# Sums spread by two rounded products, and the first self attention moved in among the context units

## The edit

The tile `rsum_diag` becomes twice as wide and of type F32R: VectorE rounds the reciprocal sums, takes what the rounding left, and puts both parts on diagonals in one operation over 512 columns. TensorE spreads them by two F32R products with a rounded copy of the ones, which GpSimd makes once, into the same place in PSUM. `cross_scaled` is cut out of `cross_quantised`, and in the last group it stands ahead of `row_sums`. In the opening the turning of the first queries and keys, the first self scores, their maximum, exponentials, sums and division move ahead of the last three context units of group 1 on every engine; the first values' product and the split of group 1's own weights move too. The statistics of group 1's queries and keys read PSUM and stand ahead of `row_sums` in group 0.

```diff
...
         sT, pT = sb("sT", [P, TT, 2 * P]), [sb(f"pT{i}", [P, UNIT, 2 * P]) for i in range(2)]
-        diag, rsum_rows = sb("rsum_diag", [P, HPG, P]), sb("rsum_rows", [P, HPG * P])
+        diag, rsum_rows = sb("rsum_diag", [P, 2 * HPG, P], F32R), sb("rsum_rows", [P, HPG * P])
+        smx_parts, ones_r = sb("smx_parts", [P, 2 * HPG], F32R), sb("ones_r", [P, P], F32R)
         ys, es, yx, ex = (sb(n, [P, 2 * P], BF16) for n in ("y_self", "e_self", "y_cross", "e_cross"))
...
         small = lambda *use: order.append((use, 4))
-        for use in (("X", 0, 0), ("X", 0, 1), ("HT",), ("X", 0, 2), ("P", 0), ("XT", 0, 0), ("X", 1, 0), ("XT", 0, 1), ("X", 1, 1), ("QK", 0), ("X", 1, 2)):
+        for use in (("X", 0, 0), ("X", 0, 1), ("HT",), ("X", 0, 2), ("P", 0), ("XT", 0, 0), ("X", 1, 0), ("QK", 0), ("XT", 0, 1), ("X", 1, 1), ("X", 1, 2)):
             big(*use)
-        small("X", 0, 3), small("V", 0), small("X", 1, 3)
+        small("X", 0, 3), small("SS", 0), small("V", 0), small("X", 1, 3)
         for g in range(GROUPS):
...
                 big("T", g - 1, 2), small("T", g - 1, 3)
-            big("C", g, 0, 0), small("SS", g)
+            big("C", g, 0, 0)
+            if g:
+                small("SS", g)
...
             def qk_centred(f):
+                if f == 1:
+                    pool.wait_ge(s["qk_copied"], f)
                 rows = qk_raw[:, f % 2]
...
+            def self_normed(g):
+                pool.wait_ge(s["rsum_self"], g + 1)
+                pool.tensor_tensor(carrier[:], sms[:, 0:1], sms[:, 0:1], ALU.mult)
+                for n in range(HPG):
+                    last = pool.tensor_scalar(probs_s[:, n], probs_s[:, n], sms[:, n:n + 1], 1.0, ALU.mult, ALU.mult)
+                last.then_inc(s["norm_self"], 1)
+
             def output_weights_low(g):
...
             pool.memset(ssq[:], 1.0).then_inc(s["memsets"], 1)
+            pool.tensor_copy(ones_r[:], const["ones"][:]).then_inc(s["memsets"], 1)
             layernorm_root(pool, nm, LN_ABC, mv, rstd, const)
...
             first_value_weights()
+            pool.wait_ge(s["x_normed"], 2)
+            low_group(pool, wb, 1, "own")
+            self_normed(0)
             x_roots(1, 0)
-            low_group(pool, wb, 1, "own")
+            x_roots(1, 1)
             for g in range(GROUPS):
                 f, more, project = g + 1, g + 1 < GROUPS, 0 < g < GROUPS - 1
-                pool.wait_ge(s["rsum_self"], g + 1)
-                pool.tensor_tensor(carrier[:], sms[:, 0:1], sms[:, 0:1], ALU.mult)
-                for n in range(HPG):
-                    last = pool.tensor_scalar(probs_s[:, n], probs_s[:, n], sms[:, n:n + 1], 1.0, ALU.mult, ALU.mult)
-                last.then_inc(s["norm_self"], 1)
-                if g == 0:
-                    x_roots(1, 1)
                 if g:
+                    self_normed(g)
                     output_weights_low(g - 1)
...
                 ps = at("P", f)
+                if f == 1:
+                    act.wait_ge(s["qk_stat"], 3)
                 pair_of = ps[:, 1].rearrange("p (t j d) -> p j t d", t=TT, j=2)
...
             high_group(act, wb, 1, "ctx")
+            sl.wait_full(act, "P", 0)
+            high_group(act, wb, 1, "own")
             x_turned(0, 0)
             x_drained(1, 0)
+            qk_turned(0)
             x_turned(0, 1)
+            self_exp(0)
             x_drained(1, 1)
-            qk_turned(0)
+            x_drained(1, 2)
             first_values_copied()
-            high_group(act, wb, 1, "own")
-            x_drained(1, 2)
             x_drained(1, 3)
...
                     ternary_clipped(FF_WEIGHTS - 1)
-                self_exp(g)
+                if g:
+                    self_exp(g)
                 cross_exp(g, 0)
...
             def inputs_stats(f):
-                dve.wait_ge(s["qk_copied"], f)
+                if f == 1:
+                    sl.wait_full(dve, "P", f)
+                    rows = [at("P", f)[:, 0, n * P:(n + 1) * P] for n in range(4)] + [qk_raw[:, 1, n] for n in range(4, 6)]
+                else:
+                    dve.wait_ge(s["qk_copied"], f)
+                    rows = [qk_raw[:, f % 2, n] for n in range(6)]
                 for n in range(6):
-                    last = dve.bn_stats(qk_stats[:, n], qk_raw[:, f % 2, n])
+                    last = dve.bn_stats(qk_stats[:, n], rows[n])
                 last.then_inc(s["qk_stat"], 1)
...
                 dve.reciprocal(smx[:], smx[:]).then_inc(s["rsum_cross"], 1)
-                dve.wait_ge(s["rsum_cross"], g + 1)
-                dve.tensor_tensor(diag[:], ident[:].unsqueeze(1).broadcast_to([P, HPG, P]), smx[:].unsqueeze(2).broadcast_to([P, HPG, P]), ALU.mult).then_inc(s["diag_ready"], 1)
+                dve.wait_ge(s["rsum_cross"], 3 * g + 1)
+                dve.tensor_copy(smx_parts[:, 0:HPG], smx[:]).then_inc(s["rsum_cross"], 1)
+                dve.wait_ge(s["rsum_cross"], 3 * g + 2)
+                dve.tensor_tensor(smx_parts[:, HPG:], smx[:], smx_parts[:, 0:HPG].bitcast(F32), ALU.subtract).then_inc(s["rsum_cross"], 1)
+                dve.wait_ge(s["rsum_cross"], 3 * g + 3)
+                dve.tensor_tensor(diag[:], ident[:].unsqueeze(1).broadcast_to([P, 2 * HPG, P]), smx_parts[:].bitcast(F32).unsqueeze(2).broadcast_to([P, 2 * HPG, P]), ALU.mult).then_inc(s["diag_ready"], 1)
...
-            def cross_quantised(g):
+            def cross_scaled(g):
                 sl.wait_full(dve, "OX", g)
...
                 sl.release(last, "OX", g)
+
+            def cross_quantised(g):
                 sl.wait_out(dve, "OX", g)
...
             x_normed(0, 1)
+            x_stats(1, 0)
+            self_max(0)
+            x_split(0, 1)
+            qk_split(0)
+            self_sum(0)
             round_fp8_halfway(dve, y_all[:, 1], e_all[:, 1], s["rounded_v"], 0)
             round_fp8_finish(dve, y_all[:, 1], e_all[:, 1], wide_all[:, 1], xq_all[:, 1], s["rounded_v"], 0)
-            x_stats(1, 0)
-            x_split(0, 1)
             x_stats(1, 1)
-            qk_split(0)
             own_tokens(1, x_res, picked, x_own[:, 0])
             x_stats(1, 2)
+            x_normed(1, 0)
             x_stats(1, 3)
...
                 f, more, project = g + 1, g + 1 < GROUPS, 0 < g < GROUPS - 1
-                self_max(g)
+                if g:
+                    self_max(g)
                 row_max(g, 0, 0)
...
                 row_max_joined(g, 0)
-                self_sum(g)
+                if g:
+                    self_sum(g)
                 row_max(g, 1, 0)
                 if g == 0:
-                    x_normed(1, 0)
                     x_normed(1, 1)
...
                 row_max_joined(g, 1)
+                if g:
+                    cross_scaled(g - 1)
                 if not more:
...
                     cross_quantised(g - 1)
+                if g == 0:
+                    inputs_stats(f)
                 if more:
...
                     self_halfway(g)
-                if more:
+                if more and g:
                     inputs_stats(f)
...
             output_added(GROUPS - 2)
+            cross_scaled(GROUPS - 1)
             cross_quantised(GROUPS - 1)
...
                 pe.wait_ge(s["diag_ready"], g + 1)
-                pe.matmul(at("OX", g)[:, 0, 2 * P:], const["ones"][:], flat(diag), start=True, stop=True).then_inc(s["rows_ready"], 1)
+                if g == 0:
+                    pe.wait_ge(s["memsets"], 2)
+                pe.matmul(at("OX", g)[:, 0, 2 * P:], ones_r[:], flat(diag)[:, 0:2 * P], start=True, stop=False)
+                pe.matmul(at("OX", g)[:, 0, 2 * P:], ones_r[:], flat(diag)[:, 2 * P:], start=False, stop=True).then_inc(s["rows_ready"], 1)
...
             x_projected(1, 0)
+            qk_turned(0)
             x_turned(0, 1)
+            self_scores(0)
             x_projected(1, 1)
-            qk_turned(0)
+            x_projected(1, 2)
             first_values()
-            x_projected(1, 2)
             x_projected(1, 3)
...
                     probs_turned(0, 3)
-                if g == 0:
-                    self_scores(g)
                 scores(g, 0, 0)
...
```

## The program it belongs to

```python
def _gqa(q, k, v):
    scores = jnp.einsum('bsghd,btgd->bghst', q, k) * scale
    p = jax.nn.softmax(scores, axis=-1)
    return jnp.einsum('bghst,btgd->bsghd', p, v)
...
core = _gqa(q, k, v).reshape(b, s, nh * d)          # self: 256 keys
kvx = jnp.einsum('bsi,oi->bso', cond, w_kv_x)       # context: 1601 rows
kx = _ln(kx.reshape(b, sc, g, d), kxln_w, kxln_b)
xout = _gqa(qx, kx, vx).reshape(b, s, nh * d)       # cross: 1601 keys
catq = _div_clamp_fp8(jnp.concatenate([core, xout], axis=-1), proj_smooth)
return jnp.einsum('bsi,oi->bso', catq, wproj) * (proj_in_scale * proj_w_scale)
```

## Where the time went without the edit

| | |
|---|---|
| time, median of 3 runs | 418.28 us (417.37 to 418.99) |
| the profiled execution | 417.26 us |
| its span, slowest core (core 3) | 415.5 us |
| TensorE busy, whole span | 373.3 us (90%) |
| VectorE, ScalarE, GpSimd busy | 268.4, 250.4, 226.7 us (65%, 60%, 55%) |
| TensorE busy in 140 to 150, 160 to 170, 170 to 180 us | 7.34, 7.66, 7.24 us of 10 |
| TensorE busy in 190 to 200, 200 to 210 us | 10.00, 10.00 us of 10 |
| granted TensorE clock, mean of core 3 | 0.980 |

### Profiler output for the unedited kernel

One profiled execution on the slowest core, in us unless ns is written; L12 is line 12 of the kernel. 1 busy time (PEld: TensorE's weight loads), 2 busy tenths in 40 slices (PEclk: granted clock), 3 DMA queues, 4 the chain that ended last, 5 costly groups with the idle time before them and its releaser, 6 DMA issues. The chain is left out here.

```text
span 415.5 us, 6902 instructions; the slowest of 8 cores (409.9 to 415.5 us)
## 1 busy us (share of the span) xinstructions
PE 373.3 (90%) x2594; PEld 346.5 (83%) x2594; DVE 268.4 (65%) x587; ACT 250.4 (60%) x449; POOL 226.7 (55%) x213
## 2 busy tenths in 40 slices
PE   1998899999778777789999999999999999997894
PEld 1988788998678676689999999999989999987773
DVE  2175767778567877667657757668568466563554
ACT  3436355363315536677687787696897887676132
POOL 2444839677425425677756656567577575552130
PEclk9999999999899889998999999999999999999998
DMA  7740470701004022002402403301041201001000
GB/s 201 247 162 0 129 275 8 254 1 52 0 2 168 2 101 91 11 2 84 170 1 81 174 0 116 139 2 53 21 183 50 98 31 53 2 5 47 0 2 13
DMA packets 7520, 31.47 MB, mean 76 GB/s; under 512 B 2112, under 2 KB 2368, under 8 KB 5184
## 3 DMA queue, kind: packets, MB, share of 16 engines
q1 hardware_dynamic: 7488, 31.04, 21.6%
HBM read 30.90 MB, written 0.13 MB: 75 GB/s over the span
## 5 line engine op out<-in xcount | busy, mean ns | idle before, releaser
L139 PE MATMUL b_slot<-wb_hi,ctx_features_hi 128*128 128x256 f32 (+1 forms) x208 | 62.8, 302 | 1.0 <-PEq L162 1.0
L140 PE MATMUL b_slot<-wb_lo,ctx_features_hi 128*128 128x256 f32 (+1 forms) x208 | 59.5, 286 | 0.0
L141 PE MATMUL b_slot<-wb_hi,ctx_features_lo 128*128 128x256 f32 (+1 forms) x208 | 59.2, 284 | 0.0
L1562 PE MATMUL b_slot<-pT,vx 128*128 128x256 f32 (+1 forms) x208 | 50.1, 379 | 0.0
L744 POOL TENSOR_TENSOR wb_lo<-wb_raw,wb_hi 128x512 fp32r<-128x512 f32 (+1 forms) x16 | 39.3, 2462 | 16.5 <-ACT wb_hi L738 8.0
L931 POOL TENSOR_TENSOR rx<-ssq,neg_half 128x8 f32<-128x8 f32 (+1 forms) x16 | 23.5, 1471 | 36.3 <-DVE ssq L1200 36.3
L1562 PEld LDWEIGHTS b_slot<-pT,vx 128*128 128x128 f32 (+1 forms) x208 | 38.1, 190 | 3.8
L1274 DVE TENSOR_REDUCE mxp<-b_slot 128x1 f32<-128x800 f32 (+1 forms) x32 | 31.0, 986 | 15.6 <-PE b_slot L141 15.5
L139 PEld LDWEIGHTS b_slot<-wb_hi,ctx_features_hi 128*128 128x128 f32 (+1 forms) x208 | 39.5, 190 | 1.5 <-issue 1.2
L1074 ACT ACTIVATE probs_cross<-b_slot,mxx 128x800 f32<-128x800 f32 (+1 forms) x32 | 29.4, 925 | 18.1 <-DVE mxx L1278 17.7
L140 PEld LDWEIGHTS b_slot<-wb_lo,ctx_features_hi 128*128 128x128 f32 (+1 forms) x208 | 39.3, 189 | 0.6
(11 more groups left out here) (319 smaller groups left out, 1147.9 us busy)
## 6 DMA issues: line engine op xcount, KB each, us to landing
wb_raw<-dram_w_group SPq DMA_DIRECT2D x8, 1024.0 KB, 9.1
vg_raw<-dram_abc_vg SPq DMA_DIRECT2D x4, 1024.0 KB, 7.4
wp_raw<-dram_w_proj SPq DMA_DIRECT2D x8, 512.0 KB, 4.3
sqk_raw<-dram_abc_sqk SPq DMA_DIRECT2D x3, 768.0 KB, 6.0
wo_raw<-dram_abc_wo SPq DMA_DIRECT2D x4, 512.0 KB, 4.9
ff_raw<-dram_w_gate SPq DMA_DIRECT2D x2, 1024.0 KB, 6.9
ff_raw<-dram_w_up SPq DMA_DIRECT2D x2, 1024.0 KB, 7.1
ff_raw<-dram_w_down SPq DMA_DIRECT2D x2, 1024.0 KB, 6.7
```

The lines of the kernel that those rows point to most:

```text
L139: pe.matmul(out, lh, rh, start=first, stop=False, **kw)
L140: pe.matmul(out, lh, rl, start=False, stop=False, **kw)
L141: return pe.matmul(out, ll, rh, start=False, stop=last, **kw)
L1562: last = pe.matmul(at("OX", g)[:, 0, 0:2 * P], vx[g % 2][0:r, t], pT[m % 2][0:r, i], start=t == 0, stop=t == CT - 1)
```

## On the chip

Faster: a run takes 1.7% less time than it did.

The changed kernel takes 411.2 us (median, 410.62 to 412.21), the kernel before 418.55 us beside it. The ratio is 0.983, 95% interval 0.980 to 0.986, which is 5.8 to 8.4 us. The profiled execution took 410.69 us, and its slowest core, core 6, has a span of 408.9 us against 415.5 us.

What follows compares the result with a forecast made beforehand. The prediction took TensorE to set stage two's time, waiting only in the opening. From 418.3 us it took 1.5 us for the product and 3.2 us net for the opening, giving 413.6 us, range 411.4 to 416.4.

Steps and rivals of the forecast that it cites:

- The opening, 3.2 us forecast: Opening of stage two, 140 to 184 us: reordering frees 5.0 us of TensorE's waits, less 1.8 us for new ones.
- four waits that shrink or go and two that come: Opening: divided probabilities 1.5 us, small bank 1.5, group 1's norming 0.7, second keys 1.3; two new waits cost 1.8.
- The three waits that were to go: Opening: waits for divided probabilities (1.5 us), the shared small bank (1.5 us) and group 1's normed queries and keys (0.7 us).
- the 1.3 counted: Opening: turning the first queries fills about half of the 2.7 us wait ahead of L1494, 1.3 us.
- The new waits, counted at 1.8 us: Opening: last context unit waits for first values to leave the small bank, fourth score unit for first exponentials; 1.8 us.
- The product, 1.5 us forecast: Spread of the sums: two F32R products for two fp32 passes save about 0.19 us in each of eight groups.
- stay hidden: Spread of the sums: VectorE's extra work, an estimated 0.7 us a group, was expected not to delay TensorE.
- the slack of one full group, 1.4 us near 288 us: Group near 288 us: the diagonal was ready 1.4 us before TensorE came to it, the ground for expecting hidden work.
- Its opening sentence: Stage two: TensorE sets the time and from 190 us on has no idle time worth naming.
- The range: Whole kernel: 411.4 to 416.4 us around a predicted 413.6 us; faster by over 0.5% given 0.84.
- The other side, 423.7 us: Opening loses 2 us, later diagonal costs 0.7 us in seven groups, 1.5 us saved; slower by over 0.5% given 0.04.

## Looking back

### Why the prediction was right in direction and short of the size

The main cause is the new order of the opening. With the old product put back the kernel took 411.99 us, against 418.51 us before; with the late statistics put back as well, so that the early self attention is left, 412.72 us, and with the early statistics alone 415.34 us, both against 418.16 us before. The first two also read the cross output early in the last group, which is worth 0.46 us there. TensorE's list had stood behind the softmax of the first self scores, behind the shared small bank, and behind rows that VectorE and GpSimd normed late; moved ahead, the same work fits into time in which TensorE has context units to do. The rest is time lost at a lower clock. As (1 - clock) x span, an estimate, the slowest core lost 8.2 us over 16 runs of the kernel before and 7.0 us over the four of the changed one. The new product has little part in it: on top of the new opening it is worth 0.4 us by the lengths of the sections and 0.8 us by the medians, which the intervals don't separate from nothing, and alone it makes the kernel 1.2 us slower (419.75 us).

Core 6 can be followed through both traces; its spans are 415.2 and 408.9 us. From the first context product to the end of the second stage it took 6.8 us less. Of that, 2.4 us are ahead of the first scores, 3.1 us between the first and the second group's scores, 1.2 us in six groups at 0.2 us, and 0.1 us in the last. Of the 2.4 us about 2.0 are the clock, since this section took 37.1 us with the stretch of half clock and 35.1 us with the wait filled by products that compute nothing.

**The opening, 3.2 us forecast.** The net gain was forecast from four waits that shrink or go and two that come; it was right in kind and rather low. By the lowest of eight cores, which leaves out most of what the clock costs, the opening is 4.0 us shorter: 0.9 us from the first context product to the first scores (35.1 to 34.2) and 3.1 us from these to the scores of the second group (22.33 to 19.25). With the old product put back the two are 1.0 and 3.4 us, 4.4 us in all. The three waits that were to go, for the divided probabilities, the small bank and group 1's normed rows, did go. On core 6 the 2.7 us ahead of the second keys became 1.1 us, with 0.7 us ahead of the turned queries, so 0.9 us came back of the 1.3 counted. The new waits, counted at 1.8 us, are 1.9 us: 1.1 for the copy of the first values, 0.8 for the first exponentials. Not counted were the wait for the rounded keys (1.5 us), which the early statistics take away (0.7 us are left with them alone, none in the changed kernel), the one ahead of the turning of group 1's keys (0.9 us), which the early self attention takes away, and the wait for the diagonal, which came (1.4 us instead of 0.2).

**The product, 1.5 us forecast.** The two rounded products were to save 0.19 us in each of eight groups, and the 0.7 us that VectorE needs more were to stay hidden. Here the step that failed is that they stay hidden. The size of the saving was right, 0.2 us in each of the six full groups. The 0.7 us was right as well: from the start of the reciprocal to the end of the diagonal VectorE takes 1.29 us instead of 0.62 in group 0. It is hidden in the full groups: in the kernel before the diagonal was ready 1.46 to 2.19 us before TensorE's spread in groups 1 to 6, and 0.8 to 1.5 us are left of that. It is not hidden in the first group, where that slack was 0.05 us, nor in the last, where it was 0.57 us. With the new opening TensorE stands and waits there, 1.4 us with the new diagonal against 0.7 with the old one in group 0, and 1.5 against 0.8 us in the last. Waits of core 6, 350 to 392 us, in the kernel before, in the changed one, and in it with the old product put back:

```profile
PE b_slot L1553 <- DVE y_cross L1300: 1.2, 1, 1.2
...
PE b_slot L1590 <- DVE rsum_diag L1313: 1.5, 1, 1.5
...
PE b_slot L1582 <- DVE rsum_diag L1307: 0.8, 1, 0.8
```

The sections around them are 0.33 us (19.25 against 18.92) and 0.46 us (26.0 against 25.55, lowest of eight cores) longer. What is left of 1.2 us is 0.4. The forecast took the slack of one full group, 1.4 us near 288 us, for that of all eight. Its opening sentence, that TensorE has no idle time worth naming from 190 us on, misses the last group: there TensorE waited 1.6 us for the exponentials and 1.2 us ahead of the spread before the change. Nor has the sum a term for the early reading of the cross output, whose 0.46 us the new diagonal eats up again.

**The clock, not in the sum.** The forecast had no term for it, and this is the larger part of what it lacks: 2.0 of 6.8 us on core 6. The metric is the slowest of eight cores, so it is enough that one of them loses a stretch. Before, cores ran at half clock for 3.4 us behind the wait of 2.7 us, which the six cores that had it paid with 1.8 to 2.4 us. The Trainium skill says in "TensorE: Matmul & The Clock Gate", section "What's actually happening", that the array's clock is gated to 1.2 GHz after it stood idle and released by activity; the trace agrees on six of eight cores, with 0.50 granted behind the wait, and 1.00 where the wait was filled with products that compute nothing. Some was given back: seven cores of the changed kernel have such stretches in the last group, at 1.5 us for one and 3.0 us for two, where before two of eight had one.

**The range.** 411.2 us lies 0.2 us below the lower end of 411.4. The waits and the product alone would have ended near 413.3 us (418.55 less 4.0 and 1.2), well within it. That this is so near the 413.6 us of the forecast is in part luck, since the opening brought more than its term and the product less. The other 2.1 us are put down to the clock: 1.2 us by the mean clocks of the slowest cores, 2.0 us by the one section of core 6.

**The other side, 423.7 us.** The case against the change was that early self operations hold the context units back by more than they free and that the later diagonal stops TensorE in each group. They did hold TensorE up, by 1.1 and 0.8 us, but freed more than that. The later diagonal stopped TensorE in two groups, not in seven.

What stays open in part is why a stretch of half clock comes on one core and not on another that does the same. Up to the first scores the kernel before, the one with the new product alone and the one with early statistics alone order TensorE's work alike, yet six, five and two of their eight cores took 36.6 us or more from the first context product to the first scores, the others at most 35.4. These are the cores on which TensorE had waited 2.6 to 3.4 us ahead of the second keys; on the others it had waited 1.5 to 2.5 us. The wait was 3.4 us on cores without an earlier stretch near 140 us and shorter where such a stretch had slowed the products ahead of it. Why the earlier stretch falls as it does is not shown, and with the new order single cores still show a stretch behind a wait of 1.1 us.

Of the 4.2 us that putting the statistics back late cost in the changed kernel, 1.6 us are waits, and the clock is the only other thing seen to differ. The timed runs show each core's mean clock alone, so how much of the time lost there is half clock on single cores, and how much a dip of a whole die to 0.81 as in the profile of the kernel before, is open. Whether the longer wait of the last group alone brings the two stretches in a row was not tried.

### What to carry to other kernels

When a list of in-order engines opens a stage, look for work that is short but has a long chain behind it (scores, maximum, exponentials, sums, division), and start it while TensorE has independent units left; then count what each early piece holds up in a shared bank. Work that is hidden in a full round must be looked at in the first and the last round, where nothing covers it. And when a wait of TensorE is moved, look at the granted clock of all cores behind it: here the stretch of half clock behind a wait of 2.7 us cost another 2.0 us on core 6.

### What the runs showed of the hardware

A product of 256 columns in fp32 is two passes that take 379 ns each in the records, one in F32R is 280 ns; but the records overlap, and what TensorE's list gained by two F32R products in place of one fp32 product is 0.2 us in each full group (29.80 to 29.60 us): the fp32 passes start 0.215 us apart, the F32R products 0.117 us. In "FP8 and Floating Point Precision", section "TensorE Precision Notes", the Trainium skill counts four passes for true fp32; the trace shows two instructions for one such product.

The profiled execution of the kernel before shows a second kind of dip. On cores 0 to 3, and on no core of the other die, the granted clock is 0.81 from about 188.7 to 199.5 us, in work without a wait, and it ends while TensorE works on. Windows of core 1:

```profile
186.00:188.00 2.00, 2.00 (x12) 1.87 (x11) 2.00 (x3) 2.00 (x5) 2.00 (x2) 1.00 0.00 0
188.00:190.00 2.00, 2.00 (x11) 1.92 (x10) 0.69 (x3) 1.68 (x5) 1.97 (x5) 0.87 0.00 0
190.00:192.00 2.00, 2.00 (x12) 1.85 (x12) 0.99 (x1) 1.22 (x3) 2.00 (x1) 0.81 0.00 0
```

Group 1 took 31.1 us on these four cores and 29.7 us on the other four. No trace of another kernel here has it, not even that with the filled wait, where nothing near was changed; so it is no part of the account of core 6. Whether timed runs of the kernel before had it is not known. The Trainium skill, "TensorE: Matmul & The Clock Gate", section "Seeing it yourself", tells of a limiter that takes a whole die to 13/16 of the clock; the 0.81 on four cores of one die at once agrees with it.
